# Reading part of the scattered rows back before the scatter is over, in a two-layer graph kernel

## The chip, the cores and the metric

The kernel runs on one core of one Trainium2 chip. A core has TensorE (matrix products, PE in the rows, its weight loads PEld), VectorE (DVE), ScalarE (ACT), GpSimd (POOL) and SyncE (SP), which share the on-chip memories SBUF and PSUM and 16 DMA engines. SP, ACT and GpSimd start DMAs, each in the order of its own program. The metric is the device time of one execution in microseconds, the median of several.

## What is computed

There are 6,250 nodes with 128 features, and 106,250 edges sorted by their target `dst`. Layer one is a gated graph layer, layer two sums edge features into nodes:

```python
# layer 1
att = sigmoid(x[src] @ W_att[:d] + x[dst] @ W_att[d:] + b_att)
aggregated = segment_sum((x[src] @ W_msg + b_msg) * att, dst)
h_new = GRU(aggregated, x)                       # gates r, z, n
x = layernorm(x + gamma * (h_new - mean) * rsqrt(var + eps) + beta)
# layer 2
new = x @ W_node.T + segment_sum(edge_attr, dst) @ W_incoming.T \
      + segment_sum(edge_attr, src) @ W_outgoing.T + glob @ W_global.T + bias
x = layernorm(x + new)
```

The hard part is `segment_sum(edge_attr, src)`: the edges are sorted by `dst`, so their order by `src` has to be made.

## The kernel before

Nodes are cut into `NB` = 49 blocks of 128. Edges are cut into `NC` = 104 chunks of 1,024 (8 tiles of 128), four chunks are a quad.

**Sorting by source.** SP loads a chunk of `edge_attr` into one of five slots of `ea_all`; a chunk's slot comes free when its scatter has landed and its sum over `dst` is made (`load_next`). VectorE finds each edge's rank among the edges of the same source block (`find_onehot`, `find_ranks`, `sum_ranks`) and from it a row in the scratch tensor `by_src` (`find_rows`). GpSimd writes the rows of a chunk there with eight indirect DMAs (L530). In `by_src` each block has a room of 12 x 128 rows (`FULL_TILES`) and, for what comes late, a room of 7 x 128 rows (`REST_TILES`) in a region that SP has zeroed; only chunks from `LATE_CHUNK` = 56 on may write there. Row `r` of a room goes to partition `r // 12` when read back. A row carries its node number within the block in column `P`.

**Layer one.** The work over `dst` runs in 45 panels of 7 units (315 units; loop over `n`, with panel `uu` and part `m`). For a unit VectorE makes one-hots (`find_hots`, L963, every second unit, bf16) and weighs a slice of the panel (`weigh`, L975); TensorE counts (`count`, L1345) and multiplies the panel before with the message table (`sum_panel`, L1354); ScalarE makes the sigmoids of the panel after (L561). Between them, at units fixed in `sums_at`, `quads_at` and `groups_at`, stand the chunk sums of layer two (`find_in` L981, `sum_in` L1268, `add_in` L991), the quads' ranks and the groups of windows. Each engine's queue follows this written order. After the last panel the aggregates come back from DRAM, and the GRU runs in 25 steps of 250 nodes: gates on TensorE (L1385 to L1388), sigmoids (L626, L627), `gru_pre` (L1029, L1031) and `gru_mix` (L1036 to L1043) on VectorE, tanh (L631). 13 chunk sums are spread over the steps (`sums_late`).

**The switch.** VectorE then counts what did not fit (L1065 to L1078). If the count is not zero, a general path redoes everything; with these inputs it isn't taken. `general_done` (L1138) opens the tail.

**The tail.** SP waits for `general_done` and for all scatters (L453), then loads the rooms of a block window by window into two slots of `back_rows` (L459 for the 12 tiles, L463 for the 7; `ea_all`'s memory). VectorE compares column `P` of each row with the 128 node numbers (`find_back`, L1147), TensorE sums rows by one-hots (`sum_back`, L1438), ScalarE copies the sum into `acc_out` (`keep_out`, L659). 13 windows come first (`EARLY_WINDOWS`); then, for each group of four blocks, three windows run beside the normalisation of layer one, the projection (`project`, L1459 to L1461), the bias, the last normalisation and the store.

## Time and profile before

| | us |
|---|---|
| median of 3 runs | 1563.71 |
| lowest, highest | 1562.94, 1566.05 |
| the profiled execution, its own time | 1561.96 |
| its span in the profile | 1560.1 |

| engine | busy us | share of the span |
|---|---|---|
| TensorE | 1314.4 | 84% |
| VectorE | 1230.1 | 79% |
| GpSimd | 973.1 | 62% |
| ScalarE | 771.8 | 49% |

Shares are means over three stages: panels to about 1060 us, the GRU with late sums to 1222 us, and the tail from 1248 us. GpSimd works only in the first two, TensorE in all. The rows that the prediction rests on follow below, after the change.

### The profile page before, as it was taken

To read this page: it belongs to the slowest core of one execution; us is meant where nothing else is said; L and a number is where in the kernel's file an instruction comes from. 1 tells how busy PE (TensorE), PEld (TensorE's weight loads), DVE (VectorE), ACT (ScalarE), POOL (GpSimd) and SP (SyncE) were. 2 spreads that over 40 slices of the span, in tenths; PEclk is the share of its full clock that TensorE was granted. 3 is DMA by queue.
4 is the path that set the end of the run, shared out by engine and by line. 5 is a ranking of instruction groups with operands and counts; after the bars stand their busy time and mean duration, and the time that the engine had idled before them with its cause. 6 is when DMAs were issued, how large, how long until landed. Compare 5 with 4: busy or idle time off the path is not lost.

```text
span 1560.1 us, 28581 instructions
## 1 busy us (share of the span) xinstructions
PE 1314.4 (84%) x10341; PEld 1236.7 (79%) x10341; DVE 1230.1 (79%) x2140; ACT 771.8 (49%) x2467; POOL 973.1 (62%) x964
## 2 busy tenths in 40 slices
PE   2679899989989998988989998896887267889986
PEld 2668889988888898887988888886776267889986
DVE  9679999999989999978998899891566144677765
ACT  0077677767767777766766677660222000112112
POOL 2778788888788888887887888777777700000000
PEclk9859999999999999999999999998898589999999
DMA  5397555555556543333333333336432166667764
GB/s 175 91 230 177 148 136 137 152 135 141 141 144 159 136 129 102 93 96 98 103 96 105 100 94 108 96 107 233 132 107 91 56 227 214 220 223 230 242 214 134
DMA packets 224418, 224.29 MB, mean 144 GB/s; under 512 B 21372, under 2 KB 196866, under 8 KB 223762
## 3 DMA queue, kind: packets, MB, share of 16 engines
q1 hardware_dynamic: 182644, 151.52, 34.0%
q0 software_dynamic: 27264, 57.60, 11.9%
q10 hardware_dynamic: 14366, 13.30, 3.6%
q8 instruction: 84, 1.38, 0.4%
q14 instruction: 60, 0.49, 0.1%
HBM read 133.25 MB, written 89.09 MB: 143 GB/s over the span
## 4 chain that ended last, share of the span: by engine, by line
POOL 57%; issue 17%; PE 12%; DMA 6%; DVE 5%; SPq 1%; ACT 0%; POOLq 0%; DVEq 0%
POOL by_src L530 54%; PE ps L1438 9%; DMA ea_all<-by_src 6%; DVE hot L1147 2%; POOL ea_all L506 2%; PE ps L1312 1%; SPq L418 1%; PE ps L1298 1%; PE ps L1461 1%; PE ps L1459 1%; PE ps L1460 1%; SPq L420 1%; POOL fetched_src L499 0%; POOL fetched_dst L497 0%; DVE col L725 0%
## 5 line engine op out<-in xcount | busy, mean ns | idle before, releaser
L530 POOL DMA_INDIRECT by_src<-ea_all,scatter_all x832 | 912.9, 1097 | 259.6 <-issue 239.1
L561 ACT ACTIVATE panels<-b_ring,table_all 128x140 f32<-128x140 f32 x2205 | 680.2, 397 | 278.6 <-PE ps L1354 278.6
L1354 PE MATMUL ps<-panels,table_all 128*128 128x140 f32 x4410 | 586.3, 288 | 22.0 <-ACT agg_ring L571 22.0
L1354 PEld LDWEIGHTS ps<-panels,table_all 128*128 128x128 f32 x4410 | 554.9, 194 | 28.5 <-issue 26.7
L975 DVE TENSOR_TENSOR panels<-panels,ps 128x980 f32<-128x980 f32 x315 | 363.9, 1166 | 63.9 <-PE ps L1345 35.2
L963 DVE TENSOR_TENSOR hots_all<-tab_all 128x1968 bf16<-128x1968 bf16 (+1 forms) x316 | 280.8, 928 | 0.0
L1268 PE MATMUL ps<-hot,ea_all 128*128 128x72 f32 x1664 | 226.0, 295 | 43.2 <-DVE acc_in L991 24.2
L1268 PEld LDWEIGHTS ps<-hot,ea_all 128*128 128x128 f32 x1664 | 216.5, 211 | 57.8 <-issue 33.7
L1345 PE MATMUL ps<-hots_all 128*128 128x245 bf16 x1260 | 188.1, 274 | 45.9 <-DVE panels L975 45.6
L1438 PE MATMUL ps<-hot,ea_all 128*128 128x128 f32 x1176 | 145.6, 282 | 62.0 <-DVE hot L1147 56.1
L1438 PEld LDWEIGHTS ps<-hot,ea_all 128*128 128x128 f32 x1176 | 138.5, 196 | 68.6 <-DVE hot L1147 30.0
L1147 DVE TENSOR_TENSOR hot<-ps,ea_all 128x1536 f32<-128x1536 f32 x49 | 86.1, 1757 | 123.9 <-DMA ea_all<-by_src 98.3
L1345 PEld LDWEIGHTS ps<-hots_all 128*128 128x128 bf16 x1260 | 119.8, 100 | 70.2 <-issue 56.9
L659 ACT ACTIVATE table_all<-ps 128x128 f32<-128x128 f32 x49 | 13.6, 277 | 245.1 <-PE ps L1438 245.1
L1438 PE MATMUL ps<-ranks_all,ea_all 128*128 128x128 f32 x686 | 84.6, 276 | 0.0
L1438 PEld LDWEIGHTS ps<-ranks_all,ea_all 128*128 128x128 f32 x686 | 80.6, 192 | 0.0
L981 DVE TENSOR_TENSOR hot<-ps,rel 128x576 f32<-128x576 f32 x104 | 77.5, 746 | 0.0
L1029 DVE SCALAR_TENSOR_TENSOR tab_all<-ps,b_hh_sb,tab_all 128x250 f32<-128x250 f32 x25 | 11.9, 476 | 59.4 <-ACT tab_all L626 58.2
L824 DVE TENSOR_TENSOR ranks_all<-onehot,ps 128x1568 f32<-128x1568 bf16 x26 | 46.3, 1781 | 8.7 <-PE ps L1286 8.7
L626 ACT ACTIVATE tab_all<-ps,b_gate 128x250 f32<-128x250 f32 x25 | 11.7, 469 | 83.3 <-PE ps L1388 58.7
L1147 DVE TENSOR_TENSOR ranks_all<-ps,ea_all 128x896 f32<-128x896 f32 x49 | 52.4, 1070 | 0.0
L991 DVE TENSOR_TENSOR acc_in<-acc_in,ps 128x72 f32 x104 | 22.6, 217 | 30.5 <-PE ps L1268 30.5
(208 smaller groups left out, 947.4 us busy)
## 6 DMA issues: line engine op xcount, KB each, us to landing
ea_all<-in_edge_attr SPq DMA_DIRECT2D x104, 512.0 KB, 4.7
ea_all<-by_src SPq DMA_DIRECT2D x49, 792.0 KB, 4.4
ea_all<-by_src SPq DMA_DIRECT2D x49, 462.0 KB, 4.5
by_src<-zero SPq DMA_DIRECT2D x42, 528.0 KB
by_src<-ea_all,scatter_all POOLq DMA_INDIRECT x832
messages<-table_all SPq DMA_DIRECT2D x1, 3168.0 KB
b_ring<-b_dram ACTq DMA_DIRECT2D x45, 70.0 KB, 3.4
agg_dram<-agg_ring ACTq DMA_DIRECT2D x44, 70.0 KB
```

The costliest lines, as they stand in the source:

```text
L506: nc.gpsimd.tensor_copy(ea[:, s, :, P], low[:, c]).then_inc(key_made, 1)
L530: pool.indirect_dma_start(by_src if c >= LATE_CHUNK else by_src[0:REST], bass.IndirectOffsetOnAxis(ap=scatter_all[:, c, j:j + 1], axis=0), ...
L561: last = nc.scalar.activation(panel[u % 2][:, h], b_ring[:, u % B_RING], ACT.Sigmoid, bias=table[:, h, P:P + 1])
L824: v.tensor_tensor(ranks.rearrange("p (k j) b -> p k j b", j=TPC), by_chunks, rank_bank.unsqueeze(2).to_broadcast([P, SLOTS, TPC, NB]), ALU ...
L963: last = v.tensor_tensor(o.rearrange("p w (q t) -> p w q t", t=2), no.rearrange("p (q t) -> p q t", t=2).unsqueeze(1).to_broadcast([P, BAT ...
L975: v.tensor_tensor(o, o, c_bank[n % 2].rearrange("p w (h d) -> p w h d", d=WT), ALU.mult).then_inc(weighted, 1)
L981: v.tensor_tensor(in_hot[:, c % 2], numbers[:, 0:SPAN].unsqueeze(1).to_broadcast([P, TPC, SPAN]), rel[:, c].unsqueeze(2).to_broadcast([P, ...
L1147: v.tensor_tensor(back_hot[half], every(numbers, n), tiles(rows[:, :, P], n), ALU.is_equal).then_inc(back_hot_made, 1)
L1268: last = mm(bank, values[:, j, 0:P], weights[:, j, :], start=(j == 0), stop=(j == n - 1))
L1345: last = mm(c_bank[n % 2][:, w], lo_hot[k % 2][:, at], q_hot[k % 2][:, at, 0:HQ], start=True, stop=True)
L1354: last = mm(agg_bank, table[:, h, 0:P], panel[uu % 2][:, h], start=(h == 0), stop=(h == NB - 1))
L1438: last = mm(out_bank[b % 2], back_rows[:, b % 2, FULL_TILES * half + j, 0:P], back_hot[half][:, j], start=first, stop=end)
```

## The change

Rows of `by_src` are laid out by rank first and block second: row `BASE + rank * NB + block`. So tile `t` (128 ranks) of all blocks is one region, and the blocks of a tile lie side by side. `find_rows` gets shorter: the room's base is in `reached`, ranks are counted in steps of `NB`, and rows that may not be written go to `aside` below `BASE`.

The first 8 tiles of each room (`EARLY_TILES`), full once chunk 60 has been scattered and closed to later chunks, are read back early: in 24 pairs of blocks, two units each (4 tiles of 2 blocks). 13 pairs are beside panels 32 to 44, 11 beside the first 22 GRU steps. ScalarE's queue loads a unit (`load_early`), VectorE makes the one-hots (`find_early`), TensorE sums (`sum_early`), ScalarE copies the sum (`keep_early`) and stores it to `early_dram` (`store_early`), from where `acc_out` is loaded after the GRU. The last block has only its tiles from 2 on, all in the tail.

The tail reads 11 tiles a block, for four blocks at once, in units of 4, 4 and 3 tiles (16, 16, 12 rows), through three slots; the last block's 17 tiles are two units. Two groups come before the loop (`GROUPS_FIRST`), one group per iteration after. `keep_out` moves to VectorE and adds to `acc_out`, once a group.

In layer one the one-hots of a batch of eight windows are made by four instructions instead of two, each for four windows, and the tables they read hold four groups in a ring instead of ten (`GROUPS_KEPT`). The GRU's scratch moves to `hots_all`.

```diff
+EARLY_TILES = 8
+EARLY_CHUNK = 60
+LAST_TILE = 2
+EARLY_PANEL = 32
+BACK_TILES = 4
+BACK_SLOTS = 3
+BACK_ROWS = 16
+GROUPS_KEPT = 4
-EARLY_WINDOWS = 13
-TAIL_WINDOWS = 3
+GROUPS_FIRST = 2
...
+    PAIRS = (NB - 1) // 2
+    PAIRS_BESIDE = PANELS - EARLY_PANEL
...
+        back_units = [(g, g * GROUP, GROUP, t, min(t + BACK_TILES, WINDOW_TILES))
+                      for g in range(NG) for t in range(EARLY_TILES, WINDOW_TILES, BACK_TILES)]
+        middle = (LAST_TILE + WINDOW_TILES) // 2
+        back_units += [(NG, NB - 1, 1, LAST_TILE, middle), (NG, NB - 1, 1, middle, WINDOW_TILES)]
...
+            sp.wait_ge(early_summed, 2 * PAIRS)
...
+            def load_back(i):
+                g, b, n, first, end = back_units[i]
+                s = i % BACK_SLOTS
+                if i >= BACK_SLOTS:
+                    sp.wait_ge(back_used, i - BACK_SLOTS + 1)
+                rows = by_src[BASE:].rearrange("(t p b) f -> p t (b f)", p=P, b=NB)[:, first:end, b * ROW:(b + n) * ROW]
+                sp.dma_start(back_rows[:, s, 0:n * (end - first)].rearrange("p (t b) f -> p t (b f)", b=n), rows).then_inc(back_loaded[s], 16)
...
+            def load_early(e):
+                s, k = e % 2, e // 2
+                if e >= 2:
+                    act.wait_ge(early_summed, e - 1)
+                else:
+                    for q in range(EA):
+                        act.wait_ge(scattered[q], 16 * TPC * len(range(q, EARLY_CHUNK, EA)))
+                rows = by_src[BASE:BASE + EARLY].rearrange("(t p b) f -> p t (b f)", p=P, b=NB)
+                act.dma_start(early_rows[:, s].rearrange("p (t b) f -> p t (b f)", b=2),
+                              rows[:, 4 * s:4 * s + 4, 2 * k * ROW:(2 * k + 2) * ROW]).then_inc(early_loaded[s], 16)
...
+                if uu >= EARLY_PANEL - 1 and m in (4, 5):
+                    load_early(2 * (uu + 1 - EARLY_PANEL) + m - 4)
+                if uu >= EARLY_PANEL and m == UNITS - 1:
+                    act.wait_ge(part_summed, NPARTS * uu)
+                    keep_early(uu - EARLY_PANEL)
...
+            gru_gates(0, first_gru)
+            for t in range(GS):
+                e = 2 * PAIRS_BESIDE + t
+                if e + 2 < 2 * PAIRS:
+                    load_early(e + 2)
+                if e < 2 * PAIRS and e % 2 == 1:
+                    keep_early(e // 2)
+                if t + 1 < GS:
+                    gru_gates(t + 1, first_gru)
+                if e < 2 * PAIRS and e % 2 == 1:
+                    store_early(e // 2)
+                gru_new(t, first_gru)
...
             def find_rows(i):
-                late = SLOTS * i >= LATE_CHUNK
+                c = SLOTS * i
+                most = (TRASH if c >= LATE_CHUNK else REST) - OWN
                 dve.wait_ge(place_step, place_steps[0])
+                v.scalar_tensor_tensor(place[:], place[:], float(BASE + most), place[:], ALU.is_lt, ALU.mult).then_inc(*place_done())
+                dve.wait_ge(place_step, place_steps[0])
+                if c >= EARLY_CHUNK:
+                    v.scalar_tensor_tensor(place[:], place[:], float(BASE + EARLY), place[:], ALU.is_ge, ALU.mult).then_inc(*place_done())
+                    dve.wait_ge(place_step, place_steps[0])
                 dve.wait_ge(own_made, i + 1)
...
+                v.scalar_tensor_tensor(four(scatter_all, i), place[:], aside[:, 0:1], own[:], ALU.max, ALU.add).then_inc(scatter_idx_made, 1)
...
+                    for w in range(0, BATCH, UNIT):
+                        last = v.tensor_tensor(o[:, w:w + UNIT].rearrange("p w (q t) -> p w q t", t=2),
+                                               no.rearrange("p (q t) -> p q t", t=2).unsqueeze(1).to_broadcast([P, UNIT, pairs, 2]),
+                                               of_edges[:, first + w:first + w + UNIT].unsqueeze(2).to_broadcast([P, UNIT, pairs, 2]),
+                                               ALU.is_equal)
...
+            def find_early(e):
+                dve.wait_ge(early_loaded[e % 2], 16 * (e // 2 + 1))
+                if e >= 1:
+                    dve.wait_ge(early_summed, e)
+                v.tensor_tensor(early_hot, every(numbers), tiles(early_rows[:, e % 2, :, P]), ALU.is_equal).then_inc(early_hot_made, 1)
...
+                if n // UNITS >= EARLY_PANEL and n % UNITS in (0, 2):
+                    find_early(2 * (n // UNITS - EARLY_PANEL) + n % UNITS // 2)
...
+            find_early(2 * PAIRS_BESIDE)
             gru_pre(0, first_gru)
             for t in range(GS):
                 if t + 1 < GS:
                     late_sums(t + 1)
                     gru_pre(t + 1, first_gru)
+                if 2 * PAIRS_BESIDE + t + 1 < 2 * PAIRS:
+                    find_early(2 * PAIRS_BESIDE + t + 1)
                 gru_mix(t, first_gru)
...
-            v.scalar_tensor_tensor(placed[:], bucket[:], 0.0, placed[:], ALU.is_ge, ALU.subtract)
...
+            def find_back(i):
+                g, b, n, first, end = back_units[i]
+                rows = n * (end - first)
+                if i >= 2 and i - 2 == units_of[back_units[i - 2][0]][-1]:
+                    keep_out(back_units[i - 2][0])
+                dve.wait_ge(back_loaded[i % BACK_SLOTS], 16 * (i // BACK_SLOTS + 1))
+                if i >= 2:
+                    dve.wait_ge(back_used, i - 1)
+                v.tensor_tensor(back_hot[i % 2][:, 0:rows], every(numbers, rows), tiles(back_rows[:, i % BACK_SLOTS, 0:rows, P], rows),
+                                ALU.is_equal).then_inc(back_hot_made, 1)
...
+            def sum_early(e):
+                s, k = e % 2, e // 2
+                if s == 0 and k >= 1:
+                    pe.wait_ge(early_kept, k)
+                if s == 0 and k >= PAIRS_BESIDE:
+                    begin(early_bank)
+                pe.wait_ge(early_hot_made, e + 1)
+                for j in range(TPC):
+                    w = j % 2
+                    last = mm(early_bank[:, w * P:(w + 1) * P], early_rows[:, s, j, 0:P], early_hot[:, j], start=False,
+                              stop=(k >= PAIRS_BESIDE and s == 1 and j == TPC - 1))
+                last.then_inc(early_summed, 1)
...
+                if uu >= EARLY_PANEL and m in (1, 3):
+                    sum_early(2 * (uu - EARLY_PANEL) + m // 2)
...
                 gru_gates(t, first_gru)
+                if 2 * PAIRS_BESIDE + t < 2 * PAIRS:
+                    sum_early(2 * PAIRS_BESIDE + t)
                 for c in sums_late.get(t, []):
                     sum_in(c)
```

## Rows read from the trace of the kernel before

**Rows 1.** The page's chain of work that ended last: shares of the span by engine.

```profile
POOL 57%; issue 17%; PE 12%; DMA 6%; DVE 5%; SPq 1%; ACT 0%; POOLq 0%; DVEq 0%
```

**Rows 2.** Timeline (start, length), VectorE, from the last sum to `general_done`.

```profile
1217.93 1.02 DVE L1065 SCALAR_TENSOR_TENSOR placed<-bucket,placed 128x832 bf16<-128x832 bf16 x1
...
1222.40 0.09 DVE L1138 MEMSET place<- 128x32 f32 x1 [1.38 <-issue]
```

**Rows 3.** Chain of work in order of time (start, length, what), from GpSimd's last scatter.

```profile
1245.78 2.28 DMA by_src<-ea_all,scatter_all
1248.63 5.44 DMA ea_all<-by_src
1254.10 1.77 DVE hot L1147
...
1349.48 4.48 PE ps L1438 x38
1356.64 4.26 PE ps L1438 x38
...
1541.41 4.48 PE ps L1438 x38
```

**Rows 4.** Busy microseconds (x instructions) of each engine, clock, DMA share, GB/s, by stretch.

```profile
782.80:1046.70 263.90, 239.16 (x1964) 224.38 (x1963) 237.14 (x367) 183.64 (x600) 211.16 (x208) 0.97 0.34 100
...
1092.40:1200.40 108.00, 91.56 (x444) 80.16 (x444) 67.65 (x166) 30.60 (x75) 84.46 (x93) 0.90 0.37 113
1200.40:1222.40 22.00, 14.94 (x70) 14.14 (x70) 6.40 (x18) 0.00 (x0) 16.96 (x19) 0.50 0.19 63
...
1342.80:1522.30 179.50, 163.19 (x1421) 159.49 (x1420) 131.89 (x299) 33.16 (x91) 0.00 (x0) 1.00 0.70 226
```

**Rows 5.** DMA issues: what, queue, count, KB each, median microseconds to landing.

```profile
ea_all<-in_edge_attr SPq DMA_DIRECT2D x104, 512.0 KB, 4.7
ea_all<-by_src SPq DMA_DIRECT2D x49, 792.0 KB, 4.4
```

**Rows 6.** Busy time of the scatter issues (L530) alone, x issues, to the time named.

```profile
0.00:762.10 762.10, 540.34 (x481) 0.95 0.53 137
```

**Rows 7.** Timeline of a GRU step without a late sum: sigmoid, `gru_pre`, gates.

```profile
1127.53 0.47 ACT L626 ACTIVATE tab_all<-ps,b_gate 128x250 f32<-128x250 f32 x1 [6.36 <-PE ps L1388]
...
1128.88 0.41 DVE L1036 TENSOR_TENSOR tab_all<-panels,tab_all 128x250 f32<-128x250 f32 x1
...
1129.86 0.59 PE L1385 MATMUL ps<-panels,w_ih_sb 128*128 128x250 f32 x2
...
1131.97 0.59 PE L1388 MATMUL ps<-panels,w_hh_sb 128*128 128x250 f32 x2
```

**Rows 8.** Two stretches of three GRU steps and one late sum; columns as in Rows 4.

```profile
1106.20:1119.30 13.10, 11.29 (x53) 9.87 (x52) 8.16 (x21) 3.66 (x9) 10.20 (x12) 0.87 0.33 92
...
1132.40:1143.80 11.40, 9.60 (x53) 8.55 (x52) 8.15 (x21) 3.66 (x9) 9.10 (x10) 1.00 0.33 99
```

**Rows 9.** Waits in the GRU stage: total us, times, longest.

```profile
PE ps L1268 <- DVE acc_in L991: 14.4, 8, 1.8
```

**Rows 10.** Groups by shape: busy us, mean ns of one; the one-hots of layer one.

```profile
L963 DVE TENSOR_TENSOR hots_all<-tab_all 128x1968 bf16<-128x1968 bf16 x158 | 185.5, 1174 | 0.0
...
L963 DVE TENSOR_TENSOR hots_all<-tab_all 128x1024 bf16<-128x1024 bf16 x158 | 107.6, 681 | 0.0
```

**Rows 11.** Timeline: two scatter issues of GpSimd and the one-hots between them.

```profile
612.98 0.99 POOL L530 DMA_INDIRECT by_src<-ea_all,scatter_all  x1 [0.30 <-issue]
...
613.83 1.77 DVE L963 TENSOR_TENSOR hots_all<-tab_all 128x1968 bf16<-128x1968 bf16 x2
614.28 1.57 POOL L530 DMA_INDIRECT by_src<-ea_all,scatter_all  x1 [0.30 <-issue]
```

**Rows 12.** Timeline, VectorE: first and last operation of one `find_rows`.

```profile
626.04 0.17 DVE L836 TENSOR_TENSOR place<-place,own 128x32 f32<-128x32 f32 x1
...
627.56 0.19 DVE L854 TENSOR_TENSOR scatter_all<-moved,trash 128x32 uint32<-128x32 f32 x1
```

More of the change, by code:

```diff
@@ L652, in _ @@
                         last.then_inc(g_att, 1)
-                gru_all(again)
+                gru_gates(0, again)
+                for t in range(GS):
+                    if t + 1 < GS:
+                        gru_gates(t + 1, again)
+                    gru_new(t, again)
             act.wait_ge(general_done, 1)
-            def keep_out(b):
-                act.wait_ge(back_used, 2 * (b + 1))
-                nc.scalar.activation(acc_out[:, b * P:(b + 1) * P], out_bank[b % 2], ACT.Copy).then_inc(out_kept, 1)
             def scale_h(g):
@@ L688, in _ @@
             nc.scalar.activation(bn_std, bn_var, ACT.Sqrt, bias=eps[:, 0:1]).then_inc(bn_made[1], 1)
-            for b in range(EARLY_WINDOWS):
-                keep_out(b)
             act.wait_ge(bn_made[5], 1)
@@ L694, in _ @@
             for g in range(NG + 4):
-                for n, b in enumerate(windows_at(g)):
-                    keep_out(b)
-                    if n == 0 and g <= NG:
-                        find_y_std(g)
-                if not windows_at(g) and g <= NG:
+                if g <= NG:
                     find_y_std(g)
@@ L1208, in _ @@
             v.bn_aggr(bn[:, 0:2], stats[:]).then_inc(bn_made[0], 1)
-            for half in range(2):
-                find_back(0, half)
+            find_back(0)
             dve.wait_ge(bias_ps_made, 1)
@@ L1223, in _ @@
             v.tensor_tensor(bn_shift, vecs[:, 1:2], bn_off, ALU.subtract).then_inc(bn_made[5], 1)
-            find_back(1, 1)
-            for b in range(2, EARLY_WINDOWS + 1):
-                for half in range(2):
-                    find_back(b, half)
+            for i in range(2, units_at(0)[0] + 1):
+                find_back(i)
             add_x(0)
@@ L1352, in sum_panel @@
                         pe.wait_ge(agg_kept, uu)
+                    if uu + 1 >= EARLY_PANEL:
+                        begin(beside_bank if uu + 1 < PANELS else agg_bank)
                 for h in range(PARTS_AT[m], PARTS_AT[m + 1]):
-                    last = mm(agg_bank, table[:, h, 0:P], panel[uu % 2][:, h], start=(h == 0), stop=(h == NB - 1))
+                    last = mm(agg_bank, table[:, h, 0:P], panel[uu % 2][:, h], start=(h == 0 and uu + 1 < EARLY_PANEL),
+                              stop=(h == NB - 1))
                 last.then_inc(part_summed, 1)
@@ L1405, in _ @@
             pe.wait_ge(in_added, NC)
-            for k in range(3):
-                last = mm(left_ps, n_left[:, k:k + 1], ones[:, 0:1], start=(k == 0), stop=(k == 2))
+            for k in range(2):
+                last = mm(left_ps, n_left[:, k:k + 1], ones[:, 0:1], start=(k == 0), stop=(k == 1))
             last.then_inc(left_counted, 1)
@@ L1473, in _ @@
                     turn_y(g)
[L1474 to L1475 removed]
+                for n, i in enumerate(units_at(g)):
+                    sum_back(i)
                     if n == 0 and g >= 1:
                         project(g - 1)
[L1478 removed]
+                if g >= 1 and not units_at(g):
                     project(g - 1)
```

277 lines of the change are left out of this document (121 added, 156 removed).

## The prediction

> **What bounds the kernel now.** I read the chain of work that ended last, then the busy time by stage, then single stretches. The chain is mostly GpSimd: its indirect scatters into `by_src` and its issue time hold three quarters of the span [rows 1]. The count of line 1078 is known and `general_done` is set at 1222.4 [rows 2], but the last scatter lands only at 1245.78 + 2.28 = 1248.1; only then does SP load rows back, and the read-back tail runs from there to 1560.1, 312 us [rows 3]. So the compute side has 1248.1 - 1222.4 = 25.7 us of slack against GpSimd, and no more. Beside the scatters run the 45 panels of layer one (to 1060) and the GRU (gates from 1092.4, last mix about 1200). A panel is seven weighings (L975): the stretch 782.8 to 1046.7 holds 12 panels, 22.0 us each, with TensorE busy 239 of 264 us (19.9 a panel) and VectorE 237 (19.8) [rows 4]. Neither engine has much over two free microseconds in a panel. In the GRU stage TensorE is busy 91.6 of 108.0 us, VectorE 67.7. In the tail's steady part TensorE is busy 163.2 of 179.5 us [rows 4]: it bounds there.
>
> **Part 1, the tail gets shorter.** Before: 49 windows of 19 tiles, 931. After: 12 groups of 4 blocks x 11 tiles, and 17 for the last block, 545. A tile is two TensorE instructions; 38 take 4.48 us, so a tile is 0.236 us, and between two such runs lies the projection, 1356.64 - 1353.96 = 2.7 us [rows 3]. The one-hots are 1.77 us for 12 tiles on VectorE, 0.147 a tile [rows 3]. One iteration over a group (three units: 16, 16 and 12 rows) is then 44 x 0.236 + 2.7 + 0.5 (turns) = 13.6 us on TensorE. On VectorE it is 6.5 of one-hots, 0.7 for the new `keep_out` (512 columns, the size of the other group-wide adds), and the rest: 131.9 us in ten iterations, 13.2 each, less 57 x 0.147 = 8.4, is 4.8 [rows 4]; 12.0 in all. Both are near 13, and the order is fixed: after `add_own` VectorE makes the third unit's one-hots, the moments and the next group's first unit (1.8 + 2.0 + 2.4 us) while TensorE has two units (6.6). I take 15.1 us per iteration. The first two groups before the loop: load and first one-hots 5.4 x 1.2 + 2.3 = 9, 88 tiles 21, waits 4: 34. Then iteration 0 without projection 12, nine at 15.1 = 136, the last block 8, one iteration without a unit 6, and the end that stands today after the last window, 1560.1 - 1545.9 = 14 [rows 3]. Sum 210, against 312. The loads: a full unit is 1.08 MB in runs of 2,112 bytes, which no row shows. Bounds are 792 KB in 4.4 us (runs of 6.3 KB) and 512 KB in 4.7 us (pieces of 512 B) [rows 5]: 5.5 to 9.9 us. With three slots a unit's cycle is (5.5 to 9.9 + 2.3 + 3.8) / 3 = 3.9 to 5.3 us, and 15.1 / 3 = 5.0: hidden at one end, +10 us at the other. I take the first; the large loads are nearer.
>
> **Part 2, panels 32 to 44.** Each gets two early units of 8 tiles: TensorE 2 x 8 x 0.236 = 3.8 us, VectorE 2 x 1.18 = 2.4. 13 panels: 49 us of TensorE. If all free time were used, a panel would be 19.9 + 3.8 = 23.7, +1.7; if none, +3.8. VectorE, waiting for `early_summed` at m = 2, is held once a panel behind TensorE's first unit, so I take +3.3: **+43 us** (22 to 50). The ACT queue's two loads, copy and store per panel lie beside sigmoids, where ACT is busy 184 of 264 us [rows 4]. `load_early(0)` waits for the 480 scatters of chunks below 60, which are issued by 762.1 [rows 6]; ACT reaches it in the fifth part of panel 31, four units of 3.1 us after that panel's start at the same time, about 775. Behind that wait would stand the sigmoids; it is hidden by some 10 us.
>
> **Part 3, the GRU stage.** 22 early units, one per step, +1.9 us of TensorE each. That is not the whole cost; the order is. TensorE's queue holds gates(t+1), unit(t+1), gates(t+2). VectorE makes unit(t+1)'s one-hots only after `gru_pre(t+1)`, which needs gates(t+1) and ACT's sigmoid. So from the end of gates(t+1) TensorE waits: sigmoid to the first VectorE operation to the end of `gru_pre`, 1128.88 - 1127.53 = 1.35 us [rows 7], the one-hots 1.18, and two hand-overs of about 0.1: 2.7 us. A step is gates 2.5 (six products of two instructions, from 1129.86 to 1131.97 + 0.42 [rows 7]) + 2.7 + 1.9 + 0.1 = 7.2 us, and 2.0 more in the 8 steps with a late sum. Today three steps with one sum take 11.4 or 13.1 us [rows 8]; afterwards 23.6. Today the chain of a step is hidden by the second bank; the new unit closes it. Total: 22 x 7.2 + 16 + the three last steps 12 = 186, against 107: +79.
>
> The **clock** comes on top. Of the two stretches, each with one wait for a sum, the one with granted clock 0.87 lasts 13.1 us, the one at 1.00 lasts 11.4 [rows 8]; such waits of 1.8 us stand eight times in the stage [rows 9], whose clock is 0.90 [rows 4]. A spell at 1.2 instead of 2.4 GHz thus costs 1.7 us, and most of the eight waits are followed by one. A wait of 2.7 us in every step should bring one in nearly every step. The price is 0 to 22 x 1.7 = 37 us; I take 26, in all **+105 us** (79 to 116). The Trainium skill ("TensorE: Matmul & The Clock Gate", "HAM oscillation — how this bites in real kernels") describes a kernel in which each wait between short runs of matmuls brings the slow clock back; by that rule the end of the range holds, +116. The row of 13.1 us agrees with it; the tail's steady part kept the fast clock (1.00 [rows 4]) beside waits for one-hots and loads.
>
> **Part 4, small things.** `find_hots` makes four instructions for two, 158 times. The forms of 1,968 and 1,024 elements take 1174 and 681 ns [rows 10]: 0.52 ns an element and 146 ns fixed, of which about 85 overlap (1174 + 681 - 1770 [rows 11]). So 2 x 0.061 x 158 = +19 us of VectorE. `find_rows` shrinks from ten operations, 626.04 to 627.75 = 1.7 us [rows 12] (1.3 in early quads), to two or three, 0.5 to 0.7: about -1 us x 24 quads. Net 0, -10 to +15. The Trainium skill ("VectorE: DVE Perf Modes", "The TRN2 errata — SBUF-src ops pay a fixed extra latency per instruction") puts a single operation's fixed part at about 150 cycles, 156 ns, and speaks against cutting; without overlap the split alone would cost 316 x 0.156 = 49 us. Here the overlap is seen.
> What the split can give is GpSimd's time: a scatter issue takes 0.99 us undisturbed and 1.57 when it meets L963, ending 0.25 us after it [rows 11]. But GpSimd is no longer last (below), so this is worth nothing; its cover is the compute side. At the end of the GRU stage L1065 (1.02 us [rows 2]) and a reduction like it go: -2.
>
> **The sum.** 1222.4 + 43 + 105 - 2 = 1368 for `general_done`. GpSimd needs a chunk's sum five chunks back, which stays ahead of it, so it ends before. Plus 210: span 1578 against 1560.1. The profiled execution took 1561.96, 1.9 over its span; the median of the runs, 1563.71, is 1.75 above that. **1578 + 1.9 + 1.75 = 1582 us**, slower by 1.2%. The slack that the tail's 102 us come from is paid twice over before it.
>
> **Rivals.**
> A, the clock holds: no slow spells in the GRU stage. For it: one of the two stretches held the fast clock in spite of its wait. Against: here the waits are longer and stand in every step. 1582 - 26 = 1556, faster by 0.5%. Chance 0.15.
> B, the wait is not there, because VectorE runs ahead or TensorE finds other work: the stage pays only 22 x 1.9 + 3 = 45. Point from which it decides: the one-hots would have to be ready before the gates end, which the order of both queues speaks against. 1582 - 60 = 1522. Chance 0.12. GpSimd, at 1248 or earlier through shorter locks, would still not be last (1222 + 43 + 45 - 2 = 1308).
> C, the clock stays low for whole stretches, as after 1200.4 (0.50 with TensorE busy 14.9 of 22 us [rows 4]): a step is 2.7 + 2 x 4.4 = 11.5 us, +57 over my 105. 1640 at most, 1620 with half. Chance 0.15.
> D, the edit does not bring the tail: short runs or VectorE's order make 16.5 us an iteration, and panels pay in full: +15 +7, about 1604. Chance 0.18.
> My own case 0.40 (1565 to 1600).
>
> **How the numbers follow.** The range is 1525 to 1632: it takes in B's time nearly, A, D and half of C, and leaves 0.2 out. What a measurement can tell from no change is about 0.2%, 3 us. Faster: A 0.12, B 0.12, and 0.04 of my case, 0.28. Same: 0.05. Slower: 0.67.
>
> **What would show it.** In the profile after: `general_done` at 1350 to 1385 and no wait of SP for scatters behind it (if before 1310, B); in the GRU stage a wait of TensorE for the early one-hots, 22 times 2.5 to 2.8 us, a step 7.2 to 8.9 us, granted clock 0.75 to 0.85 (1.0: A; near 0.5: C); panels 32 to 44 at 25.3 us (23.7 to 25.8), earlier panels as before within 0.4; GpSimd done before the GRU is; the tail 200 to 225 us with 15 us an iteration. The forecast falls if the early units fill waits instead of making them.

## The result and the profile after

The changed kernel takes **1542.9 us** in the median against 1563.7: the ratio is 0.985, with a 95% interval of 0.982 to 0.989. A second series gave 1545.3 us, ratio 0.989 [0.985, 0.992]. I had forecast 1582 us. The sign was wrong: it is faster by 1.1 to 1.5%, not slower by 1.2%. The time itself lies inside my range of 1525 to 1632, between the times of rivals B (1522) and A (1556). One plain word on the profiles: the execution that was profiled first took 1587.9 us, 45 us over that kernel's median, with a GRU stage of 243.5 us at a clock of 0.71, and is not typical, so the rows of after below are from the second series (an execution of span 1543.9 us).

Stretches of the changed kernel: start to end and length, busy time (x instructions) of TensorE, weight loads, VectorE, ScalarE and GpSimd, clock, DMA share, GB/s. They are the panels from number 32 on, the end of the panels up to the first `gru_pre`, the GRU up to the last mix, the count up to `general_done`, and the tail.

```profile
779.10:1096.20 317.10, 301.46 (x2511) 286.12 (x2510) 278.00 (x445) 188.33 (x612) 253.61 (x250) 0.98 0.51 148
1096.20:1124.50 28.30, 20.30 (x147) 18.98 (x146) 3.53 (x7) 1.40 (x5) 22.04 (x26) 0.88 0.94 327
1124.50:1324.30 199.80, 142.93 (x792) 126.49 (x791) 91.43 (x186) 34.30 (x85) 90.35 (x98) 0.90 0.39 116
1324.30:1345.40 21.10, 14.88 (x68) 14.09 (x68) 5.61 (x19) 0.00 (x0) 2.95 (x3) 0.50 0.36 150
1345.40:1543.90 198.50, 174.78 (x1450) 166.70 (x1450) 148.90 (x369) 37.00 (x90) 0.00 (x0) 0.94 0.63 203
```

`general_done` comes at 1345.4 instead of 1222.4 [rows 2], and the tail that follows takes 198.5 us instead of the 312 after the last scatter [rows 3]. So 123.0 us were paid where I had written 146, and 114 came back (with the 25.7 us of slack, 139) where I had written 102 and 128.

Chain of work that ended last, shares by engine, of the changed kernel. It answers to [rows 1]: GpSimd has 33% of it instead of 57%, TensorE 37% instead of 12%.

```profile
PE 37%; POOL 33%; issue 11%; DVE 10%; ACT 3%; DMA 3%; SPq 2%; DVEq 0%; ACTq 0%; POOLq 0%
```

Waits in the changed kernel (engine, line, releaser: total us, times, longest). The first is the wait that I had forecast; the second shows that GpSimd now waits for edges in the GRU stage, since their buffers come free at the pace of the late sums (six of these seven waits are of 14 us or more, and all seven lie between 1187 and 1317 us).

```profile
PE ps L1404 <- DVE hot_all L1036: 53.8, 21, 2.8
POOL by_src L550 <- DMA ea_all<-in_edge_attr: 83.9, 7, 17.1
```

Timeline of one GRU step and the beginning of the next, changed kernel (start, length, engine, line, what, [idle before, releaser]). L1036 makes an early unit's one-hots, L1404 sums by them, L1461 to L1464 are the gates, L674 the sigmoid, L1085 to L1087 `gru_pre`, L1323 a late sum.

```profile
1139.65 0.48 DVE L1085 SCALAR_TENSOR_TENSOR hots_all<-ps,b_hh_sb,hots_all 128x250 f32<-128x250 f32 x1 [4.99 <-ACT hots_all L674]
...
1140.49 1.22 DVE L1036 TENSOR_TENSOR hot_all<-ps,ea_all 128x1024 f32<-128x1024 f32 x1
...
1141.77 2.66 PE L1404 MATMUL ps<-hot_all,ea_all 128*128 128x128 f32 x16 [2.45 <-DVE hot_all L1036]
...
1144.22 1.04 PE L1461 MATMUL ps<-panels,w_ih_sb 128*128 128x250 f32 x2
...
1147.43 0.58 PE L1464 MATMUL ps<-panels,w_hh_sb 128*128 128x250 f32 x2
...
1150.67 2.05 PE L1404 MATMUL ps<-hot_all,ea_all 128*128 128x128 f32 x16 [2.65 <-DVE hot_all L1036]
...
1152.56 1.90 PE L1323 MATMUL ps<-hot_all,ea_all 128*128 128x72 f32 x16
...
1154.30 0.63 PE L1461 MATMUL ps<-panels,w_ih_sb 128*128 128x250 f32 x2
...
1156.46 0.58 PE L1464 MATMUL ps<-panels,w_hh_sb 128*128 128x250 f32 x2
```

Read it in this order. `gru_pre` waits for the sigmoid; only behind it stands L1036; TensorE waits 2.45 us and then 2.65 us. After the first wait the same sixteen instructions take 2.66 us instead of 2.05, and the gates 1147.43 + 0.58 - 1144.22 = 3.8 us instead of 1156.46 + 0.58 - 1154.30 = 2.7. That is the clock, 1.7 us in all, in the one step and not in the next. Steps come out at 7.2 us where neither a late sum nor a slow spell falls in, at 8.6 to 9.0 with either, and at 10.8 and 12.3 with both.

### The profile page after: what moved, and what is told of

Its sections match the earlier page's. It is cut to its first block, busy times and chain, and to the rows that moved or that the text cites. A ratio compares the mean times of both kernels' runs of the same rounds, so it can differ in the third digit from the quotient of the medians.

```text
span 1586.1 us, 28788 instructions
## 1 busy us (share of the span) xinstructions
PE 1375.7 (87%) x10377; PEld 1285.6 (81%) x10377; DVE 1234.4 (78%) x2305; ACT 767.9 (48%) x2442; POOL 958.2 (60%) x964
## 4 chain that ended last, share of the span: by engine, by line
PE 39%; POOL 32%; issue 11%; DVE 9%; ACT 3%; DMA 3%; SPq 1%; DVEq 0%; ACTq 0%; POOLq 0%
POOL by_src L550 30%; PE ps L1427 9%; PE ps L1404 7%; PE ps L1515 6%; PE ps L1323 5%; PE ps L1461 2%; ACT panels L581 2%; DVE hot_all L1036 2%; PE ps L1462 2%; PE ps L1416 1%; DMA ea_all<-by_src 1%; POOL ea_all L526 1%; PE ps L1366 1%; SPq L447 1%; DVE hots_all L1009 1%
## 5 line engine op out<-in xcount | busy, mean ns | idle before, releaser
L550 POOL DMA_INDIRECT by_src<-ea_all,scatter_all x832 | 895.0, 1076 | 398.2 <-issue 239.5
L1009 DVE TENSOR_TENSOR hots_all<-tab_all 128x984 bf16<-128x984 bf16 (+1 forms) x632 | 302.4, 537 | 0.0
L1323 PE MATMUL ps<-hot_all,ea_all 128*128 128x72 f32 x1664 | 227.7, 296 | 17.1 <-DVE acc_in L1045 13.0
L1323 PEld LDWEIGHTS ps<-hot_all,ea_all 128*128 128x128 f32 x1664 | 221.0, 214 | 25.5 <-issue 20.4
L1404 PE MATMUL ps<-hot_all,ea_all 128*128 128x128 f32 x768 | 126.1, 333 | 53.8 <-DVE hot_all L1036 53.8
L1416 PEld LDWEIGHTS ps<-hots_all 128*128 128x128 bf16 x1260 | 120.7, 100 | 61.1 <-issue 48.2
L1404 PEld LDWEIGHTS ps<-hot_all,ea_all 128*128 128x128 f32 x768 | 118.1, 242 | 60.2 <-DVE hot_all L1036 60.0
L1085 DVE SCALAR_TENSOR_TENSOR hots_all<-ps,b_hh_sb,hots_all 128x250 f32<-128x250 f32 x25 | 11.9, 477 | 173.4 <-ACT hots_all L674 173.2
L674 ACT ACTIVATE hots_all<-ps,b_gate 128x250 f32<-128x250 f32 x25 | 11.8, 470 | 161.8 <-PE ps L1464 158.6
L1028 DVE TENSOR_TENSOR hot_all<-ps,rel 128x576 f32<-128x576 f32 x104 | 77.5, 746 | 0.2 <-issue 0.2
L1515 PE MATMUL ps<-hot_all,ea_all 128*128 128x128 f32 x544 | 66.9, 282 | 3.3 <-DVE hot_all L1199 3.1
L1515 PEld LDWEIGHTS ps<-hot_all,ea_all 128*128 128x128 f32 x544 | 64.1, 197 | 6.1 <-DVE hot_all L1199 5.8
L1515 PE MATMUL ps<-ranks_all,ea_all 128*128 128x128 f32 x546 | 65.2, 277 | 3.0 <-DVE ranks_all L1199 2.9
L1036 DVE TENSOR_TENSOR hot_all<-ps,ea_all 128x1024 f32<-128x1024 f32 x48 | 58.4, 1216 | 11.8 <-PE ps L1404 7.7
L1515 PEld LDWEIGHTS ps<-ranks_all,ea_all 128*128 128x128 f32 x546 | 62.4, 192 | 5.5 <-DVE ranks_all L1199 5.5
L739 ACT ACTIVATE hots_all<-hots_all 128x128 f32<-128x128 f32 x49 | 20.3, 482 | 72.5 <-DVE hots_all L1265 72.5
L1461 PE MATMUL ps<-panels,w_ih_sb 128*128 128x250 f32 x100 | 47.3, 571 | 8.2 <-DMA panels<-agg_dram 8.2
```

The lines of the kernel that those rows point to most:

```text
L550: pool.indirect_dma_start(by_src if c >= LATE_CHUNK else by_src[0:BASE + REST], bass.IndirectOffsetOnAxis(ap=scatter_all[:, c, j:j + 1], a ...
L1009: last = v.tensor_tensor(o[:, w:w + UNIT].rearrange("p w (q t) -> p w q t", t=2), no.rearrange("p (q t) -> p q t", t=2).unsqueeze(1).to_br ...
L1028: v.tensor_tensor(in_hot[:, c % 2], numbers[:, 0:SPAN].unsqueeze(1).to_broadcast([P, TPC, SPAN]), rel[:, c].unsqueeze(2).to_broadcast([P, ...
L1036: v.tensor_tensor(early_hot, every(numbers), tiles(early_rows[:, e % 2, :, P]), ALU.is_equal).then_inc(early_hot_made, 1)
L1323: last = mm(bank, values[:, j, 0:P], weights[:, j, :], start=(j == 0), stop=(j == n - 1))
L1404: last = mm(early_bank[:, w * P:(w + 1) * P], early_rows[:, s, j, 0:P], early_hot[:, j], start=False, stop=(k >= PAIRS_BESIDE and s == 1 a ...
```

## The experiments

My theory, T: the GRU stage pays for an order on VectorE, not for work; the wait of about 2.7 us per step and its clock are what is left to win, and the forecast failed in its sizes only. The rivals: the cost is the early units themselves, wherever they stand; or the split of the one-hots, which I had priced at nothing, is what made the kernel faster. The ratio of each is to the kernel before on the same chip, with a 95% interval.

**e1: the changed kernel again.**

> The changed kernel as it is, for a profile of an execution near its median (the one shown took 1587.9, four others 1538 to 1547). Theory 1 (the wait is real, the clock decides the rest): TensorE again waits 2.4 to 2.8 us for the early one-hots in each of some 21 GRU steps, and the 45 us between the executions lie in the GRU stage, as a higher granted clock there (0.71 in the slow one, 0.85 or more here; steps of 7.2 to 8.9 us instead of 10.2). Rival: the stage is the same, 240 us, and the 45 us lie in the panels or in the read-back tail. Time 1540.

Measured: 1545.3 us, 0.989 [0.985, 0.992], the profile above. As the first theory has it, TensorE waits 21 times, up to 2.8 us, and the stage takes 199.8 us at a clock of 0.90.

**e2: the one-hots ahead of the gates' work.**

```diff
             for t in range(GS):
+                if 2 * PAIRS_BESIDE + t + 1 < 2 * PAIRS:
+                    find_early(2 * PAIRS_BESIDE + t + 1)
                 if t + 1 < GS:
                     late_sums(t + 1)
                     gru_pre(t + 1, first_gru)
-                if 2 * PAIRS_BESIDE + t + 1 < 2 * PAIRS:
-                    find_early(2 * PAIRS_BESIDE + t + 1)
                 gru_mix(t, first_gru)
```

> The changed kernel, with the next early unit's one-hots made before gru_pre of the next step instead of behind it. Theory 1: TensorE no longer waits for them, a GRU step falls to 4.5 to 5 us (gates 2.5, unit 1.9), the clock holds, and the stage takes 115 to 130 us: 60 to 80 us less than in the changed kernel, about 1470. Rival (the early units cost their TensorE time and loads, not the order): the wait moves to the load of the unit or to the sigmoids, steps stay above 6.5 us, less than 20 us is won.

Measured: 1469.6 us, 0.940 [0.936, 0.944]. GRU stage of this kernel, columns as before, and its timeline over one step:

```profile
1125.50:1248.80 123.30, 120.67 (x793) 110.15 (x791) 91.11 (x186) 34.39 (x85) 88.34 (x96) 0.99 0.63 186
```

```profile
1158.83 1.21 DVE L1036 TENSOR_TENSOR hot_all<-ps,ea_all 128x1024 f32<-128x1024 f32 x1
...
1161.54 0.58 PE L1464 MATMUL ps<-panels,w_hh_sb 128*128 128x250 f32 x2
1161.96 1.95 PE L1404 MATMUL ps<-hot_all,ea_all 128*128 128x128 f32 x16
1162.16 0.47 ACT L674 ACTIVATE hots_all<-ps,b_gate 128x250 f32<-128x250 f32 x1 [5.29 <-PE ps L1464]
...
1163.74 0.59 PE L1461 MATMUL ps<-panels,w_ih_sb 128*128 128x250 f32 x2
```

The one-hots are ready at 1160.04, 1.9 us before TensorE comes to the unit; it goes from gates to unit to gates without a gap, and the sigmoid runs beside the unit. The same instructions take 123.3 us instead of 199.8, TensorE is busy for 120.7 of them, the clock is 0.99. The whole gain of 75.7 us in the median lies in this stage (76.5). That decides for T against the units as work: moving two lines gives 76 us and removes none of them.

**e3 and e4: the split of the one-hots alone.** e3 takes it out of the changed kernel, e4 puts it into the kernel before.

```diff
-                    for w in range(0, BATCH, UNIT):
+                    for w in range(0, BATCH, BATCH):
```

(with `UNIT` replaced by `BATCH` in the instruction; e4 is the reverse edit at L963.)

> The changed kernel, with the layer-one one-hots of a batch again made by two instructions instead of four. Theory 1 (the split only costs VectorE fixed time, since GpSimd is no longer last): 0 to 15 us faster than the changed kernel, 1525 to 1540. Rival (the shorter instructions give GpSimd its issues back, and the panels wait for GpSimd's chunks): GpSimd's mean issue goes back from 1076 to about 1097 ns, panels 24 to 45 wait for edge loads again, 5 to 20 us slower than the changed kernel.

> The kernel before, with only the split of the one-hots into four instructions. GpSimd's scatters end last there, so the time follows them: 832 issues at 1076 instead of 1097 ns are 17 us less, about 1546, if shorter VectorE instructions shorten GpSimd's waits. Rival: the split costs VectorE 19 us in the panels and GpSimd follows the panels through the chunk slots; then the time is 1564 or above.

Measured: e3 1552.2 us, 0.993 [0.990, 0.996]; e4 1552.5 us, 0.992 [0.989, 0.995]. In the kernel before, where GpSimd is last, the split alone is worth 0.8%, 12 us. The scatters as a group, in the kernel before and in e4:

```profile
L530 POOL DMA_INDIRECT by_src<-ea_all,scatter_all x832 | 912.9, 1097 | 259.6 <-issue 239.1
```

```profile
L530 POOL DMA_INDIRECT by_src<-ea_all,scatter_all x832 | 896.3, 1077 | 259.7 <-issue 239.9
```

16.6 us less of issue time, and the last issue ends at 1233.2 instead of 1246.7: 13.5 us, the size of the gain. The time of the pair is clear of noise; the issue time of two single profiles alone would not be, since that sum goes from 883 to 912 us over the seven profiles of kernels with the full split (e1, e2 and e4 to e8), and from 907 to 913 over the three without it (before, e3, e11). In the changed kernel the split's share is the difference of e1 and e3, 0.4% or 7 us, with an uncertainty as large as itself, and the issue time doesn't show it: 907.8 us in e1, 907.4 in e3, where e3's rival had expected the mean issue to go back from 1076 to 1097 ns (both have 1091). e3 also answers the question whether the split alone made the kernel faster: without it the changed kernel is still 0.7% faster than the kernel before, and 30 us under my forecast. "Worth nothing, since GpSimd is no longer last" was wrong in its reason. The chain of the changed kernel in order of time (start, length, what), about panel 31:

```profile
753.14 0.97 POOL by_src L550
754.11 0.30 issue
754.41 2.62 DMA by_src<-ea_all,scatter_all
757.04 5.16 DMA ea_all<-in_edge_attr
762.21 0.04 issue
762.25 2.00 PE ps L1323 x16
764.25 3.88 PE ps L1427 x18
```

GpSimd is no longer last, but it holds the chain up to 754 us: a chunk's scatter frees the slot, the next edges land, and TensorE's queue waits for them at L1323. What it gains until then could move everything after it; e9 to e11 ask whether it does.

**e9 to e11: where the split works.** e9 cuts only up to the first units of panel 31, e10 only after that, e11 is e8 (below) without the cut.

```diff
+                    part = UNIT if k < 110 else BATCH
-                    for w in range(0, BATCH, UNIT):
+                    for w in range(0, BATCH, part):
```

> The changed kernel, with the one-hots of layer one cut into four instructions only up to panel 30 (k < 110) and in two instructions of full length after that. Theory A: up to about 757 us the chain of the changed kernel runs through GpSimd's scatters (a chunk's scatter frees the buffer into which the edges are loaded whose sum panel 31 needs), and what the cut gives is GpSimd's pace there; after that GpSimd is off the chain. Then this kernel keeps the gain: within 3 us of the changed kernel (1541 to 1548), panel 32 starts at 779 (+-2). Rival B: the cut helps the panels themselves, evenly, so that 14 of 45 panels lose their share of the 7 us: +2 us. Rival C: the cut matters only late, where GpSimd and the early units meet: 1552.

> The other half: two instructions of full length up to k < 110, four from there on. Theory A: the gain is gone, 1550 to 1555, panel 32 starts at 785 (+-2). Rival B: two thirds of it are gone, 1550. Rival C: it is kept, 1545.

> The best version so far (the early one-hots ahead of the gates' work on VectorE, late sums in every second step) with the one-hots of layer one in two instructions again. Theory A: that kernel's chain, too, runs through GpSimd up to the last panels, so it loses the same 5 to 9 us: 1466 to 1470 against 1461. Rival: its stage after the panels has no slack of its own against GpSimd (its last scatter is 18 us ahead of the end of the compute side), so a later GpSimd costs nothing more and fewer instructions on VectorE give something back: 1459 to 1463.

Measured: e9 1552.0 us, 0.991 [0.989, 0.993]; e10 1551.7 us, 0.990 [0.987, 0.993]; e11 1463.8 us, 0.934 [0.932, 0.936], against 0.933 for e8. By theory A e9 had to keep the gain and e10 to lose it; they came out alike, by their ratios both between e1 and e3, so theory A is not borne out. e11 came out just above its rival's 1459 to 1463, not at theory A's 1466 to 1470. In their profiles panel 32 starts at 787.9 and 784.9 us, against 779.1 in e1 and 785.0 in e3; but the first weighing itself stands anywhere from 92.3 to 97.5 us in them, and e1, e2, e5, e6 and e8, whose programs do not differ in their work up to there, start panel 32 anywhere from 772.6 to 785.1, so that single profiles can't place 5 us. What the split is worth is settled where GpSimd ends last (12 us); beside a later `general_done` it is some 3 us (e11 against e8) to 7 (e3 against e1), near what can be told apart, and where it acts stays open.

**e5: no early units in the GRU stage.**

```diff
                 gru_gates(t, first_gru)
-                if 2 * PAIRS_BESIDE + t < 2 * PAIRS:
-                    sum_early(2 * PAIRS_BESIDE + t)
```

(and the same for `find_early`, `load_early`, `keep_early` and `store_early` in the stage)

> The changed kernel without the 22 early units of the GRU stage: their loads, one-hots, products, copies and stores are left out, zeros stand in their place, so the sums over src of 22 blocks lack their first eight tiles. It prices those units where they stand. Theory 1 (the order makes them dear): the GRU stage falls from 200 us to the 102 of the kernel before, although the units' own TensorE time is 22 x 1.9 = 42 us; general_done comes at about 1245, level with GpSimd's end, and the time is about 1447. Rival (they cost their TensorE time): 42 to 50 us less than the changed kernel, about 1497.

Measured: 1455.7 us, 0.929 [0.925, 0.932]. Its GRU stage:

```profile
1130.30:1232.40 102.10, 86.67 (x426) 76.02 (x425) 66.89 (x165) 30.08 (x74) 79.34 (x86) 0.91 0.32 96
```

102.1 us, to a tenth what the kernel before takes from first `gru_pre` to last mix. So the stage's price is 97.7 us with the units in their place and 21.2 in e2's order. The time is 9 us over the first expectation (`general_done` comes at 1256.6, not at 1245) and 41 under the rival's: the units' place is what they cost.

**e6: the wait filled.** Twelve products of ones, whose result nobody reads, ahead of TensorE's wait for the early one-hots.

```diff
+                if k >= PAIRS_BESIDE:
+                    for _ in range(12):
+                        mm(ps[:, 6, 0:BANK], ones_b[:], lo_b, start=True, stop=True)
                 pe.wait_ge(early_hot_made, e + 1)
```

> The changed kernel, with twelve bf16 products of 512 columns (some 2.6 us at full clock, results unused) on TensorE in front of each wait for an early unit's one-hots in the GRU stage. It separates the clock from the wait: the wait's length stays, TensorE isn't idle in it. Theory 1: the granted clock there goes from 0.90 to 0.98 or more, every step without a late sum takes 7.2 to 7.4 us (now 7.2 or 8.9), the stage 185 to 190 us instead of 200, 10 to 15 us off the time, about 1532. Rival (the fillers cost what they take, or the clock spells come from elsewhere): the stage stays at 200 us or more.

Measured: 1522.7 us, 0.972 [0.968, 0.975]. Its GRU stage, and one wait in it:

```profile
1119.50:1303.10 183.60, 180.66 (x1058) 135.21 (x1056) 91.48 (x186) 34.31 (x85) 76.69 (x83) 0.99 0.41 121
```

```profile
1205.89 2.75 PE L1404 MATMUL ps<-ones_b 128*128 128x512 bf16 x12
1208.70 2.05 PE L1408 MATMUL ps<-hot_all,ea_all 128*128 128x128 f32 x16
```

The wait is as long as ever, now filled for 2.75 us, and from the second step to the last one with a unit the steps are 7.2 us, and 9.0 or 9.1 with a late sum. The stage shrinks from 199.8 to 183.6. With e2 and e5 the 97.7 us split into three: **21.2 are the units' work (e2), 16.2 the clock (e6), and 60.3 the order.** These are differences between kernels, and two of them are too small. In the first step the one-hots were ready, so that the filler there only adds to the step (9.3 us instead of 6.4); over the 21 steps behind it the clock is worth 19.6 us (183.5 against 163.9). And e5 has slow spells of its own (clock 0.91; five of its steps with a sum take 7.0 us, two 5.3), which e2 has not (0.99), so that the units' work is nearer to 30 us, an estimate (21.2 + 5 x 1.7). The order is what remains, and the 21 waits of 53.8 us in e1 are most of it. The median moved by 22.6 us (26 by the ratios), 6 more than the stage; in this profile panel 32 starts at 772.6 instead of 779.1, ahead of the edit.

**e7: no early units at all.**

> The changed kernel without any early unit, beside the panels or in the GRU stage; zeros stand in their place, so all sums over src but the last block's lack their first eight tiles. It shows what the shorter read-back alone is worth. Theory 1: GpSimd's scatters end last again at 1230 to 1240, the read-back takes the 198 us of the changed kernel, time 1432 to 1442: only 5 to 15 us less than with the panels' 26 units, because those push general_done from about 1217 to about 1245, into time in which GpSimd was last. Rival (the panels' units cost their 49 us of TensorE): 30 us or more less than with them.

Measured: 1450.6 us, 0.925 [0.922, 0.929], 9 us above the expectation's upper end, since GpSimd's last issue ends at 1257.5 and not at 1230 to 1240. 11.6 us of the delay lie in the experiment itself: the zeros for all 49 blocks are a store of 3,136 KB at the start, in front of the chunk loads in SP's queue (64 KB in e1), and once GpSimd waits for a chunk behind it:

```profile
109.62 0.98 POOL L549 DMA_INDIRECT by_src<-ea_all,scatter_all  x1 [11.64 <-DMA ea_all<-in_edge_attr]
```

(timeline, e7; e1 has no such wait there, and e5, with 1,472 KB of zeros, one of 3.8 us.) Without it the time would be about 1439, an estimate (1450.6 - 11.6), and inside the expectation. The chain of this kernel by engine:

```profile
POOL 61%; issue 18%; PE 11%; DVE 5%; DMA 3%; SPq 2%; ACT 0%; POOLq 0%; DVEq 0%
```

and its end, where GpSimd hands over to the tail:

```profile
1255.26 0.97 POOL by_src L549
...
1256.53 2.32 DMA by_src<-ea_all,scatter_all
...
1259.01 5.06 DMA ea_all<-by_src
1264.09 2.30 DVE hot_all L1180
```

Here `general_done` is at 1231.7, but the tail starts at 1259.0: GpSimd is last again. So from e5 to e7 the panels' 26 units cost 5 us of time as measured, and not the 39 that they add to the panels, because the slack covers the rest. With the 11.6 us taken off e7, and off e5 the 3.8 us of its own store, it is some 13 us (an estimate), still a third. Its tail, from the last issue at 1257.5 to 1453.5, is 196.0 us: the tail of part 1 stands by itself near what it is in e1 (198.5).

**e8: e2, with the late sums closer together.** Every second step instead of every third.

```diff
-                sums_late.setdefault(min(GS, sum(map(len, sums_late.values())) * 3), []).append(c)
+                sums_late.setdefault(min(GS, sum(map(len, sums_late.values())) * 2), []).append(c)
```

> The version with the one-hots made ahead (measured 0.940 of the kernel before), and the 13 late chunk sums every second GRU step instead of every third, so that none of them stands behind the GRU, where they took four times 4.2 us at half clock. Theory 1 (the compute side ends last, at 1270): general_done comes 8 to 12 us earlier, about 1460. Rival (GpSimd, whose last chunks need the sums five chunks back, ended at 1253 only because of them and is next in line): both move, GpSimd to 1240. If chunk loads are not there in time, TensorE waits in the GRU and nothing is won: 1470.

Measured: 1461.2 us, 0.933 [0.929, 0.936]. Stage row:

```profile
1125.20:1255.30 130.10, 127.99 (x857) 117.49 (x855) 93.82 (x193) 34.33 (x85) 89.96 (x98) 0.99 0.61 179
```

The stage holds four more late sums than e2's (64 TensorE instructions) and ends 6.5 us later, but nothing is left over: `general_done` comes 4.3 us after the last mix (1259.6) instead of 21.0 (1269.8), and those 21 us ran at a clock of 0.50. Of the versions that compute everything this is the best, 6.7% under the kernel before and 5.4% under the changed one. GpSimd moved too, as the rival had it: its last issue ends at 1241.4 instead of 1252.6, 18 us before `general_done`. The time is 11 us above e7's, or some 22 above what e7 would take without its own store; e7 does none of the early work, so the room beside GpSimd is used up.

## Why the prediction was wrong

The mechanism of the largest term, the GRU stage, was right; the sign came out wrong by sizes and by one term that I had left at nothing. Failed are, in this order: the 15.1 us per iteration of the tail (13.76 measured), the end of the panels (0 forecast, -8.6 measured), and the clock in the GRU stage (26 us forecast, 16 to 20 measured). Term by term, in spans (1578 forecast, 1543.9 measured). In the trace of before panel 32 starts at 782.8, the last weighing at 1060.7, the first `gru_pre` at 1097.6, and the last mix at 1199.7; after, the same four stand at 779.1, 1096.2, 1124.5 and 1324.3.

| term | predicted | measured | difference |
|---|---|---|---|
| start of panel 32 | 782.8 | 779.1 | -3.7 |
| panels 32 to 44, added | +43 | +39.2 | -3.8 |
| end of the panels to first `gru_pre`, added | 0 | -8.6 | -8.6 |
| GRU stage, added | +105 | +97.7 | -7.3 |
| count after the GRU, added | -2 | -1.6 | +0.4 |
| tail from `general_done` | 210 | 198.5 | -11.5 |
| sum | 1578.4 | 1543.9 | -34.5 |

- The table's first line is within what profiles differ by (772.6 to 785.1 in the five named at e9 to e11).
- **What bounds the kernel** was right: 25.7 us of slack, a tail of 312 us, and that both sides change. e7 shows the slack in use, e4 GpSimd as the last. Wrong was that the chunk sums would stay ahead of GpSimd: it waited 83.9 us for edges in the GRU stage, and its last issue ended at 1328.1, 3 us behind the last mix. It cost nothing, since `general_done` came at 1345.4.
- **Part 3's order was right, and nearly in size.** TensorE's wait: 2.6 us in the mean (53.8 / 21) against 2.7. Step without slow spell: 7.2 against 7.2. Stage without clock: 183.6 against 186. Granted clock: I wrote 0.75 to 0.85, it is 0.90. The mis-sized term is the clock, 16.2 us by the stages and 19.6 by the steps where I took 26 of a possible 37: at 1.7 us each, ten to twelve of the waits bring a slow spell, not fifteen. The rest of the stage grew by 81.5 us against 79 (183.6 - 102.1; I had taken 107 for the stage before), and so the term as a whole misses by 7.3. Rival A (no spell) is nearer in time, 1556, but by the errors of other terms; of its own term, 0 against 26, it misses 16 to 20 and my case 6 to 10. Rival B (no wait) isn't what the code does; as e2 it costs 21 us, less than the 45 I gave it, because the units fill TensorE's idle time: in the kernel before it is busy for only 91.6 of 108 us there [rows 4].
- **The end of the panels was the step that I left out.** I carried the stretch from the last weighing to the first `gru_pre` over unchanged. Before, TensorE's queue waited there for edges:

```profile
1065.91 3.69 PE L1268 MATMUL ps<-hot,ea_all 128*128 128x72 f32 x16 [3.57 <-DMA ea_all<-in_edge_attr]
1069.39 13.23 PE L1354 MATMUL ps<-panels,table_all 128*128 128x140 f32 x98
```

  (timeline, kernel before), and after, with the edges there in time:

```profile
1097.72 1.90 PE L1323 MATMUL ps<-hot_all,ea_all 128*128 128x72 f32 x16
1099.55 0.23 PE L1393 MATMUL ps<-zero 1*128 1x140 bf16 x1
1099.71 11.95 PE L1427 MATMUL ps<-panels,table_all 128*128 128x140 f32 x98
```

  The wait is gone (3.57), and with it the slow clock behind it (3.69 - 1.90, 13.23 - 11.95): 6.6 of the 8.6 us. The other 2 are the wait for the aggregates from DRAM, 8.00 us instead of 9.85. Two parts of the change can have made the edges early, and each is enough alone. In e3, with the early units and without the split, the wait is gone and the stretch takes 28.3 us. In e4, the kernel before with the split alone and its panels as fast as ever (274 us for the last thirteen, 278 before), it is gone too, and the stretch takes 29.7 us instead of 36.9:

```profile
1061.06 1.90 PE L1270 MATMUL ps<-hot,ea_all 128*128 128x72 f32 x16
1062.80 11.89 PE L1356 MATMUL ps<-panels,table_all 128*128 128x140 f32 x98
```

  (timeline, e4). So work that delays one engine can turn another's lateness into slack (e3), and a faster GpSimd does the same (e4); I had looked for waits that the change makes, not for those that it pays off.
- **Panels**: 39.2 against 43, inside 22 to 50: over the 90 units from the first weighing of panel 32 to the last, +3.0 us per panel of seven against 3.3. That VectorE would be held once a panel may be what was too much; no run takes it apart.
- **Tail.** The failing step is the "15.1 us per iteration". Chain of the changed kernel (start, length), three summing runs and the next iteration's:

```profile
1467.70 3.57 PE ps L1515 x32
1471.31 2.94 PE ps L1515 x24
...
1475.01 3.77 PE ps L1515 x32
...
1481.46 3.57 PE ps L1515 x32
```

  An iteration is 1481.46 - 1467.70 = 13.76 us. My own count of TensorE's work was 13.6; the 1.5 us that I put on top for the order of VectorE does not exist: in this iteration the runs follow each other without a gap, so VectorE is ahead. Nine iterations make 12 us, the whole error of the tail. The loads are hidden as taken:

```profile
ea_all<-in_edge_attr SPq DMA_DIRECT2D x104, 512.0 KB, 4.7
...
ea_all<-by_src SPq DMA_DIRECT2D x24, 1056.0 KB, 5.1
```

  (issues of the changed kernel: queue, count, KB each, us to landing). The full unit lands in 5.1 us, under the lower bound of 5.5 to 9.9 (in proportion to the row of 792 KB that bound should have been 5.9).
- **Part 4** priced VectorE's side well: the one-hots of layer one take 315.3 us instead of 293.1, +22 against +19. The other side was the miss: I had put GpSimd's gain at nothing, and it is 12 us of time where GpSimd is last (e4) and some 3 to 7 here.
- **Rival C's sum** is off: steps of 11.5 us make 69 us more than my 105, not 57 (57 is what they are over the clock's full price), so its case ends at 1651, outside the range. The measured clock of 0.90 decides against it either way.

The sign hung on a difference: +146 before `general_done` against -128 behind it. The first side was 19% too large (123 measured), the second 8% too small (139), and all errors had one direction, because at each open choice I took a value on the slow side (1.5 us of turns per iteration in the tail, 26 of 0 to 37 for the clock, 3.3 of 1.7 to 3.8 for a panel). Three such choices, 12 + (6 to 10) + 4 us, and the overlooked 8.6 are larger than the 18 us by which I called it slower. A chance of 0.67 for slower did not fit a sum whose two sides were only known to 20 us together.

## What to carry to other kernels

When work is put into an engine's idle time, look at where its producer stands in the *other* engine's queue: here two lines in VectorE's program were worth 76 us, more than three times what the whole change gained. When a forecast is a difference of two large terms, carry each term's error to the end and let the chances for the sign follow from it, and don't take the cautious value at every choice. An engine that ends early may still hold the chain until the middle of the program. And what stands in for work that an experiment leaves out has a price of its own: the zeros of e7 held GpSimd for 11.6 us at the other end of the program.

## What the runs showed of the hardware

- **A short wait costs more than itself, and not each time.** Waits of 2.4 to 2.8 us brought a spell at 1.2 GHz that cost 1.7 us in about half of the steps; products of ones in the same waits kept the clock at 0.99 and made every step with the same work alike (e6). The Trainium skill ("TensorE: Matmul & The Clock Gate", "HAM oscillation — how this bites in real kernels") lays such losses at the waits between short runs of matmuls; e6 agrees in kind.
- **What holds GpSimd's scatter issue is the one-hots, not every operation of VectorE.** In the kernel before, of 832 issues the 267 that overlap an L963 take 1317 ns in the mean; the 100 that lie beside an L975, which reads PSUM, for four fifths of their time or more take 970. Timeline of before:

```profile
602.00 0.96 POOL L530 DMA_INDIRECT by_src<-ea_all,scatter_all  x1 [0.30 <-issue]
602.32 1.17 DVE L975 TENSOR_TENSOR panels<-panels,ps 128x980 f32<-128x980 f32 x1
```

  The Trainium skill ("SBUF — State Buffer", "Who interferes with whom") says that a VectorE instruction with two SBUF inputs, as L963 is, contends with a GpSimd instruction that reads SBUF, and one with at most one SBUF input, as L975 is, does not; the row beside L963 [rows 11] and these means agree with it. The same section reports a probe in which a `tensor_tensor` did not stall DMA; here it does hold GpSimd's issues of indirect DMAs, by the same row, and the measurement decides. e4 agrees with a hold to the end of the instruction: with halves of the same operation, 324 issues that overlap one take 1200 ns in the mean instead of 1317. In the changed kernel it is 307 issues of 1253 ns with halves (e1) and 267 of 1312 without (e3); more issues meet one, each for less, and the sums come out equal.
